# Weight folding among the last row's routing, one power per pair of LayerNorms, other fill queues, no GpSimd drain, partition-major tokens

**Trace summary.** How to read it: one execution, slowest core, us unless ns; L and a number is a source line. 1 busy time by engine, 2 the same in 40 slices (tenths; PEclk the granted TensorE clock), 3 DMA queues, 4 the chain that set the end, 5 groups by cost and what they waited for, 6 DMA issues and landing times. The chain is left out here.

```text
span 1522.6 us, 29937 instructions
## 1 busy us (share of the span) xinstructions
PE 1294.2 (85%) x8079; PEld 959.2 (63%) x8079; DVE 910.3 (60%) x3717; ACT 779.5 (51%) x2347; POOL 549.0 (36%) x831
## 2 busy tenths in 40 slices
PE   6999999999999995699935999999968776199990
PEld 5666666667666664588833777777744444088870
DVE  5667777677777662343424888888746655134444
ACT  4877777787777771244312555555533333033330
POOL 2112324242323324144431333333234666534440
PEclk8999999999999997799976999999979889599995
DMA  9000000000000001122220000000000000222226
GB/s 299 2 1 2 9 9 12 8 12 7 12 8 9 9 8 43 41 63 67 63 69 14 15 15 15 15 0 1 1 1 4 25 28 28 60 58 65 61 64 169
DMA packets 66713, 53.02 MB, mean 35 GB/s; under 512 B 7309, under 2 KB 59450, under 8 KB 66586
## 3 DMA queue, kind: packets, MB, share of 16 engines
q1 hardware_dynamic: 50784, 30.45, 7.3%
q0 software_dynamic: 8896, 17.84, 3.5%
q10 hardware_dynamic: 6906, 3.26, 0.8%
HBM read 29.48 MB, written 22.05 MB: 34 GB/s over the span
## 5 line engine op out<-in xcount | busy, mean ns | idle before, releaser
L1272 ACT ACTIVATE prob<-prob,negmax 128x512 f32<-128x512 f32 (+3 forms) x512 | 282.8, 554 | 122.5 <-DVE negmax L1361 122.4
L1361 DVE CUSTOM_DVE_ANT_0 prob<-bank,mask 128x512 f32<-128x512 f32 (+3 forms) x512 | 226.8, 481 | 109.8 <-PE bank L1111 109.1
L1425 POOL TENSOR_TENSOR Vs<-Vh_sb,rinv 128x256 f32<-128x256 f32 x128 | 78.0, 609 | 390.2 <-DVE rinv L1338 390.2
L1002 POOL DMA_INDIRECT expert_out<-f_x_yb,f_x_to x142 | 136.1, 958 | 205.0 <-DVE f_x_yb L988 171.6
L1127 PE MATMUL bank<-prob,Vs 128*64 128x512 f32 (+3 forms) x1024 | 166.6, 446 | 2.8 <-ACT zT L1261 2.8
L646 POOL DMA_INDIRECT expert_in<-f_xn,f_slot x128 | 126.6, 989 | 43.5 <-issue 31.9
L926 PE MATMUL bank<-f_x_xbT,W_sb 128*128 128x256 f32 x568 | 138.1, 387 | 1.3 <-DVE f_x_xbT L962 1.3
L1127 PEld LDWEIGHTS bank<-prob,Vs 128*64 128x64 f32 x1024 | 62.3, 136 | 94.5 <-issue 82.6
L948 ACT ACTIVATE f_x_hid<-bank,cols 128x256 f32<-128x256 f32 x144 | 58.7, 473 | 117.6 <-PE bank L926 115.3
L986 DVE CAST f_x_to<-f_x_this_to 128x1 int32<-128x1 f32 x142 | 21.8, 154 | 159.1 <-PE bank L934 99.8
L926 PEld LDWEIGHTS bank<-f_x_xbT,W_sb 128*128 128x128 f32 x568 | 104.7, 194 | 13.8 <-DVE f_x_xbT L962 2.1
(11 more groups left out here) (257 smaller groups left out, 3201.9 us busy)
## 6 DMA issues: line engine op xcount, KB each, us to landing
f_x_xb<-expert_in SPq DMA_DIRECT2D x73, 130.0 KB
b_crows<-expert_out SPq DMA_DIRECT2D x16, 256.0 KB, 3.1
c_crows<-expert_out SPq DMA_DIRECT2D x16, 256.0 KB, 4.8
expert_out<-f_x_yb,f_x_to POOLq DMA_INDIRECT x142
x_sb<-in_L_attn_a_x_dram SPq DMA_DIRECT2D x8, 256.0 KB, 6.3
W_sb<-in_L_ffn_W_dram SPq DMA_DIRECT2D x1, 2048.0 KB, 9.7
expert_in<-f_xn,f_slot POOLq DMA_INDIRECT x128
out_dram<-x_sb ACTq DMA_DIRECT2D x8, 256.0 KB, 4.3
```

The lines of the kernel that those rows point to most:

```text
L1002: pool.indirect_dma_start(yg, bass.IndirectOffsetOnAxis(ap=self.to[:, t:t + 1], axis=0), self.yb[:, t, :], None).then_inc(self.stored[t], 16)
L1272: nc.scalar.activation(mine, mine, ACT.Exp, scale=-1.0, bias=negmax[:, n % 4, t, a:a + 1], accum_out=rowsum[:, n % 4, t, a:a + 1]).then_in ...
L1361: nc.vector.tensor_tensor_reduce(out=prob[:, n % 4, a, columns_of(n, which)], in0=bankS[which][a][:, 0:width[i]], in1=mask[:, T - width[i] ...
L1425: nc.gpsimd.tensor_tensor(Vs[:, m % 4, :, :].rearrange("p t (a d) -> p t a d", a=2), V_sb[:, quarter % 2, small:big + 1:big - small, pair] ...
```

**Old kernel.**

- time, median of 3 runs: 1519.74 us (1519.72 to 1520.39)
- profiled execution: 1524.38 us, span 1522.6 us
- TensorE matmul busy: 1294.2 us, 85%
- VectorE busy: 910.3 us, 60%
- ScalarE busy: 779.5 us, 51%
- GpSimd busy: 549.0 us, 36%

**Task.**

```python
def moe(x, ...):                                  # x is already layer-normalised once
    xn = (x - mu) * rsqrt(var + 1e-5) * gamma + beta          # a second LayerNorm
    probs = softmax(xn @ Wr + br)
    scores, idx = top_k(probs, 2)                             # 2 of 8 experts
    full = [relu(xn @ W1[e] + b1[e]) @ W2[e] + b2[e] for e in range(8)]
    c = einsum('ef,efh->eh', relu(b1), W2) + b2
    output = sum(scores * (full[idx] - c[idx] + c.sum(0)))
    return x + output
...
x = x + attn_a(layernorm(x)); x = x + moe(layernorm(x))
x = x + attn_b(layernorm(x)); x = x + moe(layernorm(x))
```

**Patch.**

- The folding is cut into parts (`pe_first`, `pe_second`, `pe_third` on TensorE, two on ScalarE, three on VectorE) that are issued between the steps of the last row's route; before, all of it came behind the route. It uses other PSUM banks, so that its parts can stand beside the route's.
- GpSimd works out the second factor of a LayerNorm pair from the variance directly: the power of var(1 + eps) + eps^2 takes the place of the two in a row, taken together with the first factor's power in one instruction of twice the width. For the last row of stage 1 this now comes ahead of the scatters of the row before.
- SyncE issues 6 of the 8 fills and ScalarE 2, in place of 4 and 4, in both expert stages.
- The blocks of stages 1 and 3 have no GpSimd drain, and their semaphores are cleared, and the barrier made, only at the end of the following stage.
- A token's number in `expert_out` is 512 row + 4 partition + tile in place of 512 row + 128 tile + partition, so `Combine` reads 2 KB in one piece for each partition, not four pieces of 512 bytes.

```diff
         @contextmanager
-        def stage():
+        def stage(clear=True):
...
-                nc.clear_and_free_semaphores(st.semaphores)
-                nc.all_engine_barrier()
+                if clear:
+                    nc.clear_and_free_semaphores(kept)
+                    kept.clear()
+                    nc.all_engine_barrier()
...
-                nc.gpsimd.iota(token[:, :], pattern=[[P, (B + 1) * NT]], base=0, channel_multiplier=1,
+                nc.gpsimd.iota(token[:, :], pattern=[[T, B + 1], [1, NT]], base=0, channel_multiplier=NT,
...
-                then_next(TT(pw[0], pw[1], half[:, :], ALU.pow))
...
-                then_next(TT(pw[2], pw[0], pw[0], ALU.mult))
-                then_next(TT(pw[3], pw[2], var, ALU.mult))
-                then_next(TT(pw[4], pw[3], eps[:, :], ALU.add))
-                TT(pw[2], pw[4], half[:, :], ALU.pow).then_inc(self.rstd, 1)
-                pool.wait_ge(self.rstd, START + 2 * b + 1)
-                TT(pw[5], pw[0], pw[2], ALU.mult).then_inc(self.rstd, 1)
+                TT(pw[2], var, eps[:, :], ALU.add).then_inc(self.pool_step, 1)
+                TS(pw[3], var, 1.0 + EPS, EPS * EPS, ALU.mult, ALU.add).then_inc(self.pool_step, 1)
+                pool.wait_ge(self.pool_step, START + 2 * b + 2)
+                TT(self.power[:, u, 4:6, :], self.power[:, u, 2:4, :],
+                   half[:, :].unsqueeze(1).to_broadcast([P, 2, NT]), ALU.pow).then_inc(self.rstd, 1)
                 if self.in_place:
+                    pool.wait_ge(self.rstd, START + 3 * b + 1)
+                    TT(pw[6], pw[4], unit[:, :], ALU.add).then_inc(self.rstd, 1)
+                    TT(pw[7], pw[4], mean, ALU.mult).then_inc(self.rstd, 1)
...
+            BY_SP = 6
+
...
-            with nc.Block() as block:
+            with nc.Block(no_gpsimd_drain=True) as block:
...
                     out_of(B - 1, PAIRS - 1)
+                    pe.wait_ge(v_ready, START + B * PAIRS)
+                    folding.pe_first(pe)
                     route.norm.pe_transpose(pe, B - 1, 1)
                     route.pe_logits(pe, B - 1, 1)
+                    folding.pe_second(pe)
                     route.pe_rank(pe, B - 1, 1)
-                    experts.pe_count(pe, route)
-                    pe.wait_ge(v_ready, START + B * PAIRS)
                     pe.wait_ge(zT_ready, START + B * PAIRS)
                     pe.wait_ge(x_done, START + B)
-                    folding.pe(pe, experts)
+                    experts.pe_count(pe, route)
+                    folding.pe_third(pe)
                     experts.pe_work(pe)
...
+                    folding.act_first(act)
                     route.norm.act_evacuate(act, B - 1, 1, route.xnT_ready)
                     route.act_exp(act, B - 1, 1)
-                    folding.act(act)
-                    experts.fill(act, range(E // 2, E), experts.filled[1])
+                    folding.act_second(act)
+                    experts.fill(act, range(experts.BY_SP, E), experts.filled[1])
                     experts.act_work(act)
...
                     route_stats(B - 1, 1)
+                    folding.dve_scale(dve)
                     route.dve_normalise(dve, B - 1, 1)
+                    folding.dve_c(dve)
...
-                    experts.dve_plan(dve)
-                    folding.dve(dve)
+                    experts.dve_plan(dve, route)
+                    folding.dve_last(dve)
...
+                    route.norm.pool_rstd(pool, B - 1, 1)
                     route.pool_scatter(pool, B - 2, 0)
-                    route.norm.pool_rstd(pool, B - 1, 1)
                     route.pool_scatter(pool, B - 1, 1)
...
-                    experts.fill(sp, range(E // 2), experts.filled[0])
+                    experts.fill(sp, range(experts.BY_SP), experts.filled[0])
...
-                                 yg[bass.ds(first, T), :].rearrange("(t p) d -> p t d", p=P)
+                                 yg[bass.ds(first, T), :].rearrange("(p t) d -> p t d", t=NT)
```

More of the change, by code:

```diff
@@ L309, in pool_rstd @@
             def pool_rstd(self, pool, b, u):
[L310 to L323, removed]
@@ L325, in pool_rstd_first @@
-            def pool_rstd_first(self, pool, b, u):
                 pw = [self.power[:, u, k, :] for k in range(8)]
                 mean, var = self.mv[:, u, :, 0], self.mv[:, u, :, 1]
-                TT = nc.gpsimd.tensor_tensor
-                then_next, done = self.pool_chain(pool, b, 0)
+                TT, TS = nc.gpsimd.tensor_tensor, nc.gpsimd.tensor_scalar
                 pool.wait_ge(self.moments, START + b * NT + NT)
                 if self.kind == RMS:
-                    then_next(TT(pw[1], mean, mean, ALU.mult))
-                    then_next(TT(pw[2], pw[1], var, ALU.add))
-                    then_next(TT(pw[3], pw[2], eps[:, :], ALU.add))
+                    TT(pw[1], mean, mean, ALU.mult).then_inc(self.pool_step, 1)
+                    pool.wait_ge(self.pool_step, START + 3 * b + 1)
+                    TT(pw[2], pw[1], var, ALU.add).then_inc(self.pool_step, 1)
+                    pool.wait_ge(self.pool_step, START + 3 * b + 2)
+                    TT(pw[3], pw[2], eps[:, :], ALU.add).then_inc(self.pool_step, 1)
+                    pool.wait_ge(self.pool_step, START + 3 * b + 3)
@@ L337, in pool_rstd_first @@
                     TT(pw[5], pw[3], half[:, :], ALU.pow).then_inc(self.rstd, 1)
                     return
-                then_next(TT(pw[1], var, eps[:, :], ALU.add))
                 if self.kind == LN:
+                    TT(pw[1], var, eps[:, :], ALU.add).then_inc(self.pool_step, 1)
+                    pool.wait_ge(self.pool_step, START + b + 1)
                     TT(pw[5], pw[1], half[:, :], ALU.pow).then_inc(self.rstd, 1)
                     return
-                then_next(TT(pw[0], pw[1], half[:, :], ALU.pow))
@@ L345, in pool_rstd_second @@
[L345 to L350, removed]
-                if self.in_place:
-                    TT(pw[6], pw[0], unit[:, :], ALU.add).then_inc(self.pool_step, 1)
-                    TT(pw[7], pw[0], mean, ALU.mult).then_inc(self.pool_step, 1)
-                    done[0] += 2
-                then_next(TT(pw[2], pw[0], pw[0], ALU.mult))
-                then_next(TT(pw[3], pw[2], var, ALU.mult))
-                then_next(TT(pw[4], pw[3], eps[:, :], ALU.add))
-                TT(pw[2], pw[4], half[:, :], ALU.pow).then_inc(self.rstd, 1)
-                pool.wait_ge(self.rstd, START + 2 * b + 1)
-                TT(pw[5], pw[0], pw[2], ALU.mult).then_inc(self.rstd, 1)
+                TT(pw[2], var, eps[:, :], ALU.add).then_inc(self.pool_step, 1)
@@ L362, in dve_y_to, with wait_rstd @@
+            def wait_rstd(self, eng, b, update=False):
+                per_row = 3 if self.in_place else 1
+                eng.wait_ge(self.rstd, START + per_row * b + (3 if update else 1))
             def dve_y_to(self, dve, b, u, where):
@@ L365, in dve_y_to @@
                     nc.vector.tensor_scalar(where[:, bass.ds(b * NT + t, 1), :], self.src[:, bass.ds(b * NT + t, 1), :],
-                                            self.mv[:, u, t, 0:1], self.power[:, u, 0, t:t + 1],
+                                            self.mv[:, u, t, 0:1], self.power[:, u, 4, t:t + 1],
                                             ALU.subtract, ALU.mult).then_inc(self.y, 1)
             def dve_normalise(self, dve, b, u):
-                dve.wait_ge(self.rstd, START + ((2 * b + 2) if self.kind == LN_LN else (b + 1)))
+                self.wait_rstd(dve, b)
                 for t in range(NT):
@@ L380, in dve_normalise @@
                 if self.in_place:
+                    self.wait_rstd(dve, b, update=True)
                     for t in range(NT):
@@ L674, in __init__ @@
                 self.moe_done, self.moe_copied = sem("moe_const_done", at), sem("moe_const_copied", at)
+                self.bankC, self.bankT, self.bankA = bank[1], bank[4:8], bank[4:6]
+                self.bankV, self.bankVO, self.bankM = bank[6:8], bank[2:4], bank[6:8]
                 self.scaled = sem("Wo_scaled", at)
@@ L678, in __init__, with pe_first, pe_second @@
                 self.VO_hi_ready = sem("fold_VO_hi_ready", at)
-            def pe(self, pe, experts):
+            def pe_first(self, pe):
                 pe.wait_ge(s_lin, 48)
[L683 to L689, removed]
+                for job, src in enumerate((Wq_sb, Wq_sb, Wk_sb, Wk_sb)):
+                    for m in range(4):
+                        mm = nc.tensor.transpose(self.bankT[job][:, m * P:(m + 1) * P],
+                                                 src[:, 4 * (job % 2) + m, :], ident[:, :])
+                    mm.then_inc(self.product, 1)
                 pe.wait_ge(self.rb1_ready, E)
                 pe.wait_ge(s_big, 96)
-                pe.wait_ge(experts.plan_step, 1)
                 for e in range(E):
                     for c in range(FC):
```

(72 more changed lines are left out.)

20 lines of the change are left out of this document (9 added, 11 removed).

**Forecast.** The prediction took the kernel to be bound by chains of short steps with one engine busy at a time; its terms, -12, -9, -2, -3, -3 and -1, summed to -30 us, giving 1490 us, range 1474 to 1504.

**After the run.** The kernel now needs 1.9% less time.

The kernel took 1491.70 us (median of 8 runs, 1486.63 to 1493.35) against 1519.73 us of the kernel before in the same comparison: ratio 0.9811, 95% interval 0.9795 to 0.9827, 28 us faster. The prediction was 1490 us. The profiled execution took 1491.77 us, span 1490.0 us.

The account below looks back on a forecast made before the run.

Parts of the forecast that it names:

- the folding was the largest term: End of the attention stage: with folding in the route's waits, the first expert load goes out near 606.7, not 620.39; -12 us.
- the last scatter then gates: End of the attention stage: with folding moved, the last scatter, issued by 603.83, should hold the first expert load.
- The sum over W2 ahead of the route's transposes: Last row's route on TensorE: the sum standing ahead of the transposes costs 1.7 us, taken off the 13.7 us gain.
- The borders, "half of it falls away", -9: Two stage borders, 9.6 us from last store to first load: half guessed to go without drain, clearing and barrier; -9 us.
- The LayerNorm pair in linear attention and the MLP, -6: One power less shortens VectorE's 4.00 us wait by about 2: -3 in linear attention's first two rows, -3 in MLP rows.
- The -2 behind the last MLP row: Behind the last MLP row: one power less and fewer small steps shorten VectorE's wait once, by about 2 us.
- six fills on SyncE as zero: Expert stages: six SyncE fills instead of four, which took 10.23 us, cost nothing, since ScalarE's queue gets lighter.
- Longer runs of tokens, -1: Start of two stages: longer runs of tokens per partition bring the first rows slightly earlier; -1 us.

**Why the prediction was right, and where its steps were not.**

The main cause is the place of the folding. In the kernel before, folding the weights ran behind the last row's routing and the experts waited for its end; 52.2 us passed from the attention's last addition to x until TensorE turned (transposed) the first block of the experts. With the folding in the waits of the route this took 36.5 us, 15.7 less. With the folding alone put back behind the route the kernel took 1510.79 us, 0.9907 of the kernel before in place of 0.9811, and the stretch was 52.8 us again. It took 36.5 to 39.3 us in the traces of all five kernels with the folding in the waits, 50.1 to 52.8 in those of the three with it behind the route. The other parts of the gain are the stage borders, 10 us net, and the LayerNorm pair, some 6 to 8 us. These sizes are read from traces; put back one at a time, the folding, the borders and the pair cost 14.6, 9 and 13 us, together more than the 28 us of the whole change. The split of the fills and the order of the tokens were not put back by themselves.

- **That the folding was the largest term: right; its gate was another, and so its size.** The prediction said that ScalarE's fills, issued behind the folding, hold the first load, and that the last scatter would gate once they came early: -12. The load did go out 11.8 us earlier, but the first block gained 15.7, because it was turned 6.2 us after its load in the kernel before and 2.4 us after it in the changed one. What came last before was TensorE: it reads eight block counts into registers before it works on the experts, and it read them from 621.0 to 626.1, behind the folding's last copy (619.90). With all the fills of the kernel before issued early by SyncE the time did not move (0.9993, 0.9974 to 1.0011). In the changed kernel two ends meet. TensorE's reads end at 610.4; the load went out at 608.56, and the block was turned at 610.91.
- **That the last scatter then gates: wrong.** In the changed kernel SyncE issues six fills, until 602.35, and then reads the block counts itself, until 607.8; the steps in which it waits for fills and scatters behind that took at most 0.03 us. In the other four traces with the folding in the waits this load alone came last: the first block was turned 7.6 to 11.0 us after the folding's last copy, and 6.6 to 6.7 us after it wherever the folding was last. So with the folding out of the way SyncE's own work is the next gate; fewer fills on SyncE were not tried.
- **The sum over W2 ahead of the route's transposes: a cost, as said, but mis-sized.** I took off 1.7 us for it. With the folding behind the route the last row's slots were ready 14.1 us after the last addition to x, with it in the waits 18.3 us, so the folding as a whole costs the route 4.2 us. The route's transposes came 1.3 us earlier than before even so, because GpSimd's powers came before eight scatters instead of after them and VectorE normalised 3.8 us earlier. The 7.13 us that I read for the sum in the kernel before were 53 of its 64 instructions; the whole took 9.5 us there, 7.16 us ahead of the route, and 15.4 us when put back behind it, while the scatters and six fills were under way. In the last case 5.2 us were gaps, and the granted clock was lower. What causes the gaps was not tried.
- **The borders, "half of it falls away", -9: right in the sum, wrong in the parts.** The two borders in which the drain and the clearing went lost 7.8 and 8.2 of their 10.5 and 10.95 us, and the untouched one behind linear attention grew by 5.9.
- **The LayerNorm pair in linear attention and the MLP, -6: about right in the sum.** One power of eight values for each partition took 1.67 us in place of two of 1.04 and 1.01, and VectorE's wait behind the last MLP row fell from 4.00 to 2.42 us. The MLP gained 3.5 us and the linear attention 2.3. With two powers put back the kernel took 1507.27 us, 0.9898, 13 us more; its trace shows 7.7 us of that, and about 5 stay open. The MLP gave back 5.4 us, not the 3 that I had put down to it, and linear attention 0.5, not 3. So the pair hardly explains the 2.3 us of linear attention; what does stays open. The MLP took 156.0 us in the changed kernel's trace and 157.3 to 157.7 in four others with the same pair, so its 3.5 us are good to 1 or 2.
- **The -2 behind the last MLP row did not come.** The slots were ready 15.07 us after the last addition to x instead of 16.72, but the first load came after 37.93 instead of 38.00 us. The prediction counted six fills on SyncE as zero; they took 13.77 us where four took 10.23, and ended 32.9 us after the addition in both kernels, which is where the 1.65 us went. Behind the last fill SyncE reads the block counts, and in all eight traces the load went out 5.08 to 5.11 us after that fill. No run changed this split alone. The Trainium skill, page "DMA: Bandwidth & Descriptors", section "Issuing engines are not separate DMA queues", says that issuing from several engines saves only the sequencer's issue time, usually small beside the transfer. The trace agrees that an issue is short, 0.37 us in the median for these fills. The 2.3 us for each fill come from what SyncE does around it: it reads the fill's place into a register, and until 1294, soon after GpSimd had issued its last scatter (1291.8), its steps took up to 0.70 us each, behind that 0.02 to 0.37. In stage 1 six fills took 6.91 us; what makes the steps slow was not tried.
- **Longer runs of tokens, -1: nearly nothing.** The first addition of stage 2 came 3.70 us after its load's issue, 3.76 before; in the last stage 3.71 against 4.11. The packets fell from 66713 to 54424. The Trainium skill, page "DMA: Bandwidth & Descriptors", section "Specifications", gives 512 bytes as the least transfer for the full rate. The pieces before had just that, and the trace agrees with it: four times longer pieces gained 0.06 us in one place and 0.40 in the other.

That 1490 us came so close to 1491.70 is in part luck: terms that were too small (the folding, 12 for 15.7, and the borders, 9 for 10) met two that were too large (the last route behind the MLP, and the runs of tokens).

**What to carry to other kernels.**

Before an early step is credited with a gain, look for what else the consumer needs: here the load, the start values of the semaphores and the register reads of TensorE and VectorE all stood behind one long piece of work, and moving that piece into the waits was the largest single gain, 15.7 us of the traces' 32.6. Then look for what comes last in its place: here it was SyncE, with its fills and its own register reads. A drain that is left out is paid at the next block that has one, so leave it out up to a block in which that engine is idle, and look at the border after the one that you changed.

**What the runs showed that I had not expected.**

- A block's drain of GpSimd cost 5.0 us at the end of linear attention (8.5 against 3.5), a stage without any indirect transfer of its own, where it was the first drain behind stage 1's indirect stores; with stage 1's drain in its old place this border, with its own drain and clearing, took 2.65 us.
- The same 64 matrix instructions took 7.16 us in one place and 15.4 us in another, with 5.2 us of gaps that end on no engine of the trace. In the MLP rows too VectorE's addition to x waits on a release that the trace calls remote (3.62 us before the last one).
- Eight reads of a count into a register took TensorE 5.1 us (605.4 to 610.4) and SyncE 4.1 to 5.7 us ahead of the first load. TensorE's stood on the path to the first block in the kernel before, SyncE's in the changed one.
